# The delta rule's 64 level on alternating PSUM halves, with a select in place of a mask and the block inverse on five turns

## The chip, the cores and the metric

The kernel runs on one core of one Trainium2 chip. The metric is the device time of one execution in microseconds. Before the change the median of three runs is 1168.94 us (1165.80 to 1170.18).

## The reference

A decoder layer in fp32 on x of 4 x 512 x 256: a gated delta-rule attention with its FFN, a cross-attention by autocorrelation, and a mixture of 8 experts, each followed by a layer norm. The change touches the first part only:

```python
n = layernorm(x, ln1_w, ln1_b)
q = l2norm(silu(n @ Wq)); k = l2norm(silu(n @ Wk)); v = silu(n @ Wv)      # 8 heads of 128
beta = sigmoid(n @ Wb); alpha = sigmoid(n @ Wa)
# for each t: S = alpha_t * (S - beta_t * k_t (k_t^T S)) + beta_t * k_t v_t^T ;  o_t = S^T q_t
x = x + o.reshape(b, t, H * V) @ Wo
```

The kernel computes the recurrence in chunks of 128 rows. Inside a chunk the rows depend on each other through a triangular 128x128 matrix per head, built from the products of the keys and the decays between rows; its inverse turns the values into the chunk's updates.

## The kernel before, in words

There are 16 chunks (four per sequence) of 128 rows, with 8 heads each. The stages follow one another; two of them matter.

**The projection stage** (`project_stage`) starts at about 3 us and ends at about 299 us. Its loop runs over n = 0 to 17. In turn n, TensorE projects chunk n in six pieces of 512 columns (L513), and for chunk m = n - 2 it transposes the keys (L538, between pieces 3 and 4) and multiplies them with themselves (L548, after piece 6; "key products"). ScalarE applies silu to each piece and squares q and k after the fourth. VectorE has, in this order, part 0 of the solve, the two copies of the transposed keys (L371), part 1, the sum of the squares (L378) and its addition of a small constant (L383), part 2, and the four products of keys and decays for chunk m (L394, L398; "the products"). POOL takes the power -1/2 (`unit`, L416), multiplies q and k by it (L418), and then in `far` (L423) adds a mask to the decays of the next chunk: 0 where column >= row, -1e30 elsewhere, so that the exponential makes it 0. ScalarE takes that exponential. SP stores all this to DRAM in program order, each store behind a wait.

The triangular matrices are inverted in three levels. The 32x32 diagonal blocks of four chunks are gathered into one tile with the 128 blocks (4 chunks, 8 heads, 4 blocks) on the partitions, and VectorE solves them by 31 steps of back substitution (`solve_steps`, L118 and L121, two instructions with all operands in SBUF; step s works on (s + 1)(31 - s) elements, 31 at first, 256 in the middle, 31 at the end). The blocks come back from DRAM (`load_blocks`); the result and its transpose, which POOL makes (L437), are stored (`store_solved`). Chunks 0 to 3 are solved in turns n = 6 to 9 and chunks 4 to 7 in turns 12 to 15 of this stage, each in 4 turns of 3 parts; chunks 8 to 15 are solved in the delta stage, which has its own `solve_part`. The second solve begins by waiting until both stores of the first have ended.

**The delta stage** (`delta_stage`, from about 300 to 608 us) runs over the 16 chunks. Here TensorE joins the 32x32 inverses to 64x64 (`x32` L783 and L785, `t32` L794, L796, L798) and those to 128x128 (`x64` L805, `t64` L815, "the 64 level"). x64 multiplies 64x64 matrices whose rows lie on partitions 0 to 63 (TOP) and writes all 8 heads to partitions 64 to 127 (LOW) of the bank l64; ScalarE copies them, negated, to y64 (`y64_copy`); t64 multiplies y64 with the lower inverse and writes all 8 heads to TOP of l64; `lt_copy` brings them to the inverse. Both copies are recorded at the helper's line L924. In TensorE's order a turn n is: state product with the keys (L825, not in the first chunk of a sequence), t64(n), query transposes of n + 1 (L759), Wo of n - 1 (L888), the updates (L841, waiting for `lt_copy` and for VectorE's right-hand side L1014), x32(n + 1), key-query products (L771), state products (L858, L867), t32(n + 1), outputs (L879), x64(n + 1). The weights of an fp32 product are loaded and multiplied in two records each. POOL has a `far` here too (L1124), which writes the masked decays to a second tile.

## Time and profile before

| | us |
|---|---|
| median of three runs | 1168.94 |
| profiled execution, its own time | 1174.81 |
| its span (first to last instruction) | 1173.0 |
| TensorE busy in the span | 1006.6 (86%) |
| VectorE | 618.5 (53%) |
| ScalarE | 460.0 (39%) |
| POOL | 379.9 (32%) |
| projection stage | about 3 to 299 |
| delta stage | about 300 to 608 |

Engines are named PE (TensorE), PEld (its weight loads), DVE (VectorE), ACT (ScalarE), POOL (GpSimd) and SP (the queue that issues the DMAs). A matmul's busy time is modelled and overlaps the next one's; where the time of a group matters, it is read from its start to the start of its successor. "PEclk" is the granted clock of TensorE as a share of full speed.

### The profile page before, as it was taken

To read this page: it belongs to the slowest core of one execution; us is meant where nothing else is said; L and a number is where in the kernel's file an instruction comes from. 1 tells how busy PE (TensorE), PEld (TensorE's weight loads), DVE (VectorE), ACT (ScalarE), POOL (GpSimd) and SP (SyncE) were. 2 spreads that over 40 slices of the span, in tenths; PEclk is the share of its full clock that TensorE was granted. 3 is DMA by queue.
4 is the path that set the end of the run, shared out by engine and by line. 5 is a ranking of instruction groups with operands and counts; after the bars stand their busy time and mean duration, and the time that the engine had idled before them with its cause. 6 is when DMAs were issued, how large, how long until landed. Compare 5 with 4: busy or idle time off the path is not lost. (4 is left out here: it accounts for less than half of the span.)

```text
span 1173.0 us, 19182 instructions
## 1 busy us (share of the span) xinstructions
PE 1006.6 (86%) x6743; PEld 794.7 (68%) x6744; DVE 618.5 (53%) x1498; ACT 460.0 (39%) x1007; POOL 379.9 (32%) x253
## 2 busy tenths in 40 slices
PE   5999889784499999999989998698696608999996
PEld 5555545453499999999979997677575505667664
DVE  4233795596178687735422222166877322555554
ACT  4677565453254545545424443144142101212210
POOL 1377457554342533615300001340411050112112
PEclk9999899898599999999989999799897658999998
DMA  5256656556896746556100000950000470101000
GB/s 186 81 222 211 209 165 238 167 190 202 257 285 199 232 140 187 165 172 202 31 1 2 1 1 1 363 173 7 0 0 1 138 257 25 31 29 34 29 29 1
DMA packets 109267, 142.60 MB, mean 122 GB/s; under 512 B 61441, under 2 KB 85252, under 8 KB 107014
## 3 DMA queue, kind: packets, MB, share of 16 engines
q1 hardware_dynamic: 107318, 137.35, 37.0%
q0 software_dynamic: 1872, 4.22, 1.0%
q8 instruction: 49, 0.80, 0.3%
q14 instruction: 28, 0.23, 0.1%
HBM read 91.22 MB, written 51.22 MB: 121 GB/s over the span
## 5 line engine op out<-in xcount | busy, mean ns | idle before, releaser
L513 PE MATMUL pj_p<-pj_w_qkv,pj_n_t 128*128 128x512 f32 x384 | 175.5, 608 | 1.2 <-ACT pj_act L472 1.2
L513 PEld LDWEIGHTS pj_p<-pj_w_qkv,pj_n_t 128*128 128x128 f32 x384 | 73.1, 197 | 82.0 <-issue 78.8
L472 ACT ACTIVATE pj_act<-pj_p 128x512 f32<-128x512 f32 x96 | 54.9, 594 | 87.3 <-PE pj_p L513 87.2
L1959 PE MATMUL ex_h_ps<-expert_w,ex_x_t 128*128 x184 | 86.0, 612 | 1.6 <-issue 1.0
L1978 PE MATMUL ex_y_ps<-ex_w,ex_h_t 128*128 x368 | 85.0, 385 | 2.2 <-DVE ex_h_t L2134 2.2
L1978 PEld LDWEIGHTS ex_y_ps<-ex_w,ex_h_t 128*128 128x128 f32 x368 | 69.4, 193 | 11.7 <-issue 2.9
L416 POOL TENSOR_TENSOR pj_rn<-pj_rn,pj_half 128x16 f32<-128x16 f32 x16 | 46.9, 2929 | 87.1 <-DVE pj_rn L383 86.9
L2134 DVE TENSOR_SCALAR ex_h_t<-ex_ht,ex_b_now 128x128 f32<-128x128 f32 x184 | 49.7, 343 | 35.0 <-PE ex_ht L1970 32.1
L1205 PEld LDWEIGHTS ff_f<-ff_h_t,ffn_W 128*128 128x128 f32 x512 | 62.2, 199 | 2.1 <-ACT ff_h_t L1231 1.3
L1241 ACT ACTIVATE ff_g_t<-ff_f,ffn_b 128x128 f32<-128x128 f32 x128 | 36.6, 368 | 68.0 <-PE ff_f L1205 68.0
L1205 PE MATMUL ff_f<-ff_h_t,ffn_W 128*128 128x128 f32 x512 | 62.4, 282 | 0.9 <-ACT ff_h_t L1231 0.9
L548 PE MATMUL pj_kk<-pj_k_t 128*128 128x128 f32 x256 | 39.9, 321 | 26.4 <-DVE pj_k_t L371 26.4
L548 PEld LDWEIGHTS pj_kk<-pj_k_t 128*128 128x128 f32 x256 | 38.0, 232 | 35.6 <-DVE pj_k_t L371 32.3
L2034 ACT ACTIVATE ex_row<-ex_x_in 128x258 f32<-128x258 f32 x23 | 9.6, 419 | 130.2 <-DVE ex_result L2151 130.2
L888 PE MATMUL dl_o<-ffn_Wo,dl_o_sb 128*128 128x256 f32 x256 | 59.1, 385 | 0.7 <-ACT dl_o_sb L924 0.7
L1124 POOL TENSOR_TENSOR dl_decay<-dl_gb,mask_far 128x1024 f32<-128x1024 f32 x16 | 37.7, 2356 | 66.7 <-DVE dl_attn_t L1029 43.8
L1959 PEld LDWEIGHTS ex_h_ps<-expert_w,ex_x_t 128*128 128x128 f32 x184 | 34.2, 196 | 36.9 <-issue 36.9
L418 POOL TENSOR_TENSOR pj_act<-pj_act,pj_rn 128x2048 f32<-128x2048 f32 x16 | 58.0, 3624 | 1.3
L1216 PE MATMUL ff_f<-ffn_W,ff_g_t 128*128 128x256 f32 x256 | 57.9, 379 | 0.0
L2193 POOL TENSOR_TENSOR ex_rstd<-ex_var,ex_half 128x1 f32<-128x1 f32 x23 | 13.1, 568 | 132.8 <-DVE ex_var L2158 132.8
L378 DVE TENSOR_REDUCE pj_ss<-pj_sq 128x16 f32<-128x2048 f32 x16 | 36.5, 2282 | 33.2 <-ACT pj_sq L479 33.2
L888 PEld LDWEIGHTS dl_o<-ffn_Wo,dl_o_sb 128*128 128x128 f32 x256 | 48.2, 193 | 7.0 <-ACT dl_o_sb L924 0.9
(283 smaller groups left out, 2209.7 us busy)
## 6 DMA issues: line engine op xcount, KB each, us to landing
qkv_dram<-pj_act SPq DMA_DIRECT2D x16, 1536.0 KB, 7.7
pj_decay<-grow_dram SPq DMA_DIRECT2D x16, 512.0 KB, 4.7
kt_dram<-pj_k_t SPq DMA_DIRECT2D x16, 512.0 KB, 6.0
dl_q_in<-qkv_dram SPq DMA_DIRECT2D x16, 512.0 KB, 4.2
dl_gb<-grow_dram SPq DMA_DIRECT2D x16, 512.0 KB, 5.2
dl_k_t<-kt_dram SPq DMA_DIRECT2D x16, 512.0 KB, 6.8
dl_v_in<-qkv_dram SPq DMA_DIRECT2D x16, 512.0 KB, 4.1
expert_w<-in_ffn_W SPq DMA_DIRECT2D x8, 1024.0 KB, 12.2
```

Of the source, the lines that this page charges most:

```text
L416: nc.gpsimd.tensor_tensor(rn[:, u, :], rn[:, u, :], half[:], ALU.pow).then_inc(pow_ready, 1)
L418: nc.gpsimd.tensor_tensor(qk, qk, rn[:, u, :].unsqueeze(2).broadcast_to([P, 2 * H, HD]), ALU.mult).then_inc(unit_ready, 1)
L472: nc.scalar.activation(act[:, n % SLOTS, j * 512:(j + 1) * 512], proj[(6 * n + c) % 4][:], ACT.Silu).then_inc(act_ready, 1)
L513: last = nc.tensor.matmul(proj[(6 * n + c) % 4][:], n_t[:, n, k, :], w_qkv[:, k, j * 512:(j + 1) * 512], start=(k == 0), stop=(k == KD - 1))
L548: last = nc.tensor.matmul(kk[g][:, h, :], k_t[m % 2][:, hh, :], k_t[m % 2][:, hh, :], start=True, stop=True, skip_group_check=True)
L888: last = nc.tensor.matmul(at, o_sb[:, h, :], wo[:, h, :], start=(h == 0), stop=(h == H - 1), skip_group_check=True)
L1124: nc.gpsimd.tensor_tensor(decay[:], gb[n % 2][:], mask_far[:].unsqueeze(1).broadcast_to([P, H, P]), ALU.add).then_inc(far_ready, 1)
L1205: last = nc.tensor.matmul(ps_f1[f // 4][:, f % 4, :], w1[:, k, f * P:(f + 1) * P], h_t[:, k, :], start=(k == 0), stop=(k == KD - 1), skip_ ...
L1216: last = nc.tensor.matmul(ps_f2[:], g_t[:, f, :], w2[:, f, :], start=(f == 0), stop=(f == FT - 1))
L1959: last = nc.tensor.matmul(ps_h[i][:], x_t[:, k, :], w1[:, ds(e, 1), k, i * 512:(i + 1) * 512].rearrange("p o f -> p (o f)"), start=(k == 0 ...
L1978: last = nc.tensor.matmul(ps_y[:], h_t[:, f, :], w2[:, ds(e, 1), f, :].rearrange("p o d -> p (o d)"), start=(f == 0), stop=(f == FT - 1))
L2134: V.tensor_scalar(h_t[:, 4 * i + f, :], ps_ht[i][:, f, :], b1_now[:, 4 * i + f:4 * i + f + 1], 0.0, ALU.add, ALU.max).then_inc(relu_ready, 1)
```

## The change

Four edits:

1. At the 64 level the odd heads of x64 go to TOP of l64 and those of t64 to LOW; even heads stay where they were. Each of the two copies becomes two, one for the even and one for the odd heads, and the semaphores count two per chunk.
2. In both stages `far` is an `affine_select` on POOL with one input, which keeps an element where column - row >= 0 and puts -1e30 elsewhere. The mask, its tile and its load go.
3. The solve of the projection stage is spread over five turns. Its first two parts are empty, the third has steps 0 and 1, and the other four turns have 7, 7, 7 and 8 steps.
4. POOL's transposing copy of the first solve moves from turn 10 to turn 11. `store_solved(0)` is written at the start of turn 12 instead of the end of turn 11, which is the same place of SP's order.

```diff
@@ project_stage, sync @@
-            sp.dma_start(mask_far[:], a["mask_far"]).then_inc(mask_loaded, 16)
...
             for n in range(NT + LAG):
+                if n == 12:
+                    store_solved(0)
...
                 if n in (5, 11):
-                    load_blocks(n // 6)
-                if n in (11, 17):
-                    store_solved(n // 6 - 1)
+                    load_blocks(n // 11)
+                if n == 17:
+                    store_solved(1)
@@ project_stage, vector @@
                 g, turn = divmod(n - 6, 6)
-                if not 0 <= g < 2 or turn > 3:
+                if not 0 <= g < 2 or turn > 4:
                     return
-                lo, hi = (0, 2, 5, 7, 9, 12, 15, 17, 20, 23, 25, 28, BS - 1)[3 * turn + part:3 * turn + part + 2]
+                lo, hi = (0, 0, 0, 2, 4, 7, 9, 11, 14, 16, 18, 21, 23, 26, 28, BS - 1)[3 * turn + part:3 * turn + part + 2]
+                if lo == hi:
+                    return
@@ project_stage, gpsimd @@
-                nc.gpsimd.tensor_tensor(decay[n % DECAYS][:], decay[n % DECAYS][:],
-                                        mask_far[:].unsqueeze(1).broadcast_to([P, H, P]), ALU.add).then_inc(far_ready, 1)
+                nc.gpsimd.affine_select(decay[n % DECAYS][:], decay[n % DECAYS][:], [[0, H], [1, P]], ALU.is_ge, SHUT,
+                                        base=0, channel_multiplier=-1).then_inc(far_ready, 1)
...
-                if n in (10, 16):
-                    pool.wait_ge(step_done, 2 * (BS - 1) * (n // 6))
+                if n in (11, 16):
+                    pool.wait_ge(step_done, 2 * (BS - 1) * (n // 5 - 1))
@@ delta_stage, tensor @@
             def x64(n):
                 pe.wait_ge(lt32_ready, 3 * n + 1)
                 for h in range(H):
-                    last = nc.tensor.matmul(l64[LOW, h, :], a64[n % 2][TOP, h, :], ltop[n % 2][TOP, h, :],
+                    last = nc.tensor.matmul(l64[TOP if h % 2 else LOW, h, :], a64[n % 2][TOP, h, :], ltop[n % 2][TOP, h, :],
...
             def t64(n):
-                pe.wait_ge(y64_ready, n + 1)
+                pe.wait_ge(y64_ready, 2 * n + 2)
                 pe.wait_ge(lt32_ready, 3 * n + 3)
                 if n:
-                    pe.wait_ge(lt_ready, n)
+                    pe.wait_ge(lt_ready, 2 * n)
                 for h in range(H):
-                    last = nc.tensor.matmul(l64[TOP, h, :], y64[LOW, h, :], tinv_t[n % 2][LOW, h, LOW],
+                    last = nc.tensor.matmul(l64[LOW if h % 2 else TOP, h, :], y64[LOW, h, :], tinv_t[n % 2][LOW, h, LOW],
...
@@ delta_stage, scalar @@
             def y64_copy(n):
                 act.wait_ge(x64_done, n + 1)
-                copy(y64[LOW, :, :], l64[LOW, :, :], y64_ready, -1.0)
+                for i, half in enumerate((LOW, TOP)):
+                    copy(y64[LOW, i:H:2, :], l64[half, i:H:2, :], y64_ready, -1.0)
...
-                copy(tinv_t[n % 2][TOP, :, LOW], l64[TOP, :, :], lt_ready)
+                for i, half in enumerate((TOP, LOW)):
+                    copy(tinv_t[n % 2][TOP, i:H:2, LOW], l64[half, i:H:2, :], lt_ready)
@@ delta_stage, gpsimd @@
-                nc.gpsimd.tensor_tensor(decay[:], gb[n % 2][:], mask_far[:].unsqueeze(1).broadcast_to([P, H, P]),
-                                        ALU.add).then_inc(far_ready, 1)
+                nc.gpsimd.affine_select(decay[:], gb[n % 2][:], [[0, H], [1, P]], ALU.is_ge, SHUT,
+                                        base=0, channel_multiplier=-1).then_inc(far_ready, 1)
```

VectorE's order in turn 6 of the projection stage, before. pj_upper is the inverse that grows, pj_blocks the 32x32 blocks, pj_k_t the transposed keys, pj_ss the sums of squares:

```order
L340 MEMSET pj_upper 128x1024
L344 MEMSET pj_upper 128x32
L118 TENSOR_TENSOR pj_outer<-pj_blocks,pj_upper 128x31
L121 TENSOR_TENSOR pj_upper<-pj_upper,pj_outer 128x31
L118 TENSOR_TENSOR pj_outer<-pj_blocks,pj_upper 128x60
L121 TENSOR_TENSOR pj_upper<-pj_upper,pj_outer 128x30x2
L371 COPY pj_k_t<-pj_tk 128x512 x2
L118 TENSOR_TENSOR pj_outer<-pj_blocks,pj_upper 128x87
```

The same turn of the changed kernel, whose lines lie 2 further down:

```order
L373 COPY pj_k_t<-pj_tk 128x512 x2
L380 TENSOR_REDUCE pj_ss<-pj_sq 128x16
L385 TENSOR_SCALAR pj_rn<-pj_ss 128x16
L340 MEMSET pj_upper 128x1024
L344 MEMSET pj_upper 128x32
L118 TENSOR_TENSOR pj_outer<-pj_blocks,pj_upper 128x31
L121 TENSOR_TENSOR pj_upper<-pj_upper,pj_outer 128x31
L118 TENSOR_TENSOR pj_outer<-pj_blocks,pj_upper 128x60
L121 TENSOR_TENSOR pj_upper<-pj_upper,pj_outer 128x30x2
L396 TENSOR_TENSOR pj_a_top<-pj_kk,pj_decay 128x4x2x32
```

The first step, and with it the wait for the blocks, has moved from ahead of the key copies to behind the sum of squares.

ScalarE's order around the 64 level of one chunk in the delta stage, before (dl_l is the bank l64, dl_o the outputs, dl_eg the exponentials of the next chunk):

```order
L924 ACTIVATE dl_o_sb<-dl_o 128x512 x2
L924 ACTIVATE dl_y<-dl_l 64x512
L933 ACTIVATE dl_eg<-dl_gb 128x512 x2
L924 ACTIVATE dl_tinv_t<-dl_l 64x8x64
L924 ACTIVATE dl_q_t<-dl_q 128x512 x2
```

And in the changed kernel:

```order
L925 ACTIVATE dl_o_sb<-dl_o 128x512 x2
L925 ACTIVATE dl_y<-dl_l 64x4x64 x2
L934 ACTIVATE dl_eg<-dl_gb 128x512 x2
L925 ACTIVATE dl_tinv_t<-dl_l 64x4x64 x2
L925 ACTIVATE dl_q_t<-dl_q 128x512 x2
```

The places are the same; each of the two copies of 64x512 has become two of 64x256.

## Rows read from the trace of the kernel before

**Rows 1.** Busy time by stretch, columns as headed; "x" counts instructions.
```profile
core 0: us, PE busy (x) PEld busy (x) DVE busy (x) ACT busy (x) POOL busy (x), PEclk, DMA share, GB/s
49.00:298.00 249.00, 208.82 (x741) 118.02 (x739) 152.87 (x255) 136.38 (x248) 146.06 (x50) 0.93 0.59 198
...
180.95:205.50 24.55, 24.55 (x94) 13.72 (x93) 10.33 (x16) 13.51 (x21) 18.20 (x8) 1.00 0.73 241
322.30:596.90 274.60, 271.94 (x3326) 254.79 (x3326) 179.98 (x347) 138.41 (x322) 107.38 (x60) 0.99 0.58 173
```

**Rows 2.** TensorE's waits, projection stage, then delta: total us, times, longest.
```profile
PE pj_kk L548 <- DVE pj_k_t L371: 26.4, 8, 6.9
...
PE dl_u L841 <- DVE dl_v_in L1014: 0.6, 1, 0.6
```

**Rows 3.** Timeline of TensorE, chunk 7: start, us, engine, line, count [idle before].
```profile
443.67 1.14 PE L805 MATMUL dl_l<-dl_ltop,dl_a 64*64 64x64 f32 x16
...
444.75 2.05 PE L825 MATMUL dl_u<-dl_state,dl_kg_t 128*128 128x128 f32 x16
...
446.73 1.14 PE L815 MATMUL dl_l<-dl_tinv_t,dl_y 64*64 64x64 f32 x16
```

**Rows 4.** Timeline of TensorE, t32 ahead of them and its successor.
```profile
441.06 0.21 PE L794 MATMUL dl_l<-dl_y,dl_tinv_t 32*32 32x32 f32 x1
...
441.57 0.19 PE L798 MATMUL dl_l<-dl_tinv_t,dl_y 32*32 32x32 f32 x1
...
441.69 2.05 PE L879 MATMUL dl_o<-dl_attn_t,dl_y 128*128 128x128 f32 x16
```

**Rows 5.** Timeline, chunk 4, the first of a sequence.
```profile
387.48 1.14 PE L805 MATMUL dl_l<-dl_ltop,dl_a 64*64 64x64 f32 x16
...
389.30 0.91 PE L815 MATMUL dl_l<-dl_tinv_t,dl_y 64*64 64x64 f32 x12 [0.68 <-ACT dl_y L924]
```

**Rows 6.** Groups of the delta stage by shape: busy us, mean ns | idle before.
```profile
L924 ACT ACTIVATE dl_y<-dl_l 64x512 f32<-64x512 f32 x16 | 9.5, 592 | 8.4 <-PE dl_l L805 8.4
...
L924 ACT ACTIVATE dl_y<-dl_l 128x256 f32<-128x256 f32 x16 | 6.1, 384 | 3.6 <-PE dl_l L785 3.6
```

**Rows 7.** VectorE, projection stage: two timeline rows, and a step's group.
```profile
123.76 0.20 DVE L118 TENSOR_TENSOR pj_outer<-pj_blocks,pj_upper 128x31 f32<-128x31 f32 x1 [9.96 <-DMA pj_blocks<-blocks_dram]
...
219.34 0.91 DVE L340 MEMSET pj_upper<- 128x1024 f32 x1 [13.84 <-DMA solved_dram<-pj_lower]
...
L118 DVE TENSOR_TENSOR pj_outer<-pj_blocks,pj_upper 128x255 f32<-128x255 f32 x4 | 1.7, 424 | 0.1
```

**Rows 8.** Timeline of TensorE, key products of turns 6, 10, 11 and 12.
```profile
125.38 3.78 PE L548 MATMUL pj_kk<-pj_k_t 128*128 128x128 f32 x16 [3.20 <-DVE pj_k_t L371]
...
189.06 1.95 PE L548 MATMUL pj_kk<-pj_k_t 128*128 128x128 f32 x16
...
202.03 1.95 PE L548 MATMUL pj_kk<-pj_k_t 128*128 128x128 f32 x16
...
222.09 3.78 PE L548 MATMUL pj_kk<-pj_k_t 128*128 128x128 f32 x16 [6.94 <-DVE pj_k_t L371]
```

**Rows 9.** Timeline of POOL and VectorE in turn 7.
```profile
133.18 3.71 POOL L418 TENSOR_TENSOR pj_act<-pj_act,pj_rn 128x2048 f32<-128x2048 f32 x1
...
133.47 3.66 DVE L118 TENSOR_TENSOR pj_outer<-pj_blocks,pj_upper 128x207 f32<-128x207 f32 x1
...
137.16 2.41 DVE L121 TENSOR_TENSOR pj_upper<-pj_upper,pj_outer 128x207 f32<-128x207 f32 x1
```

**Rows 10.** POOL: the page's group of far, and three timeline rows.
```profile
L1124 POOL TENSOR_TENSOR dl_decay<-dl_gb,mask_far 128x1024 f32<-128x1024 f32 x16 | 37.7, 2356 | 66.7 <-DVE dl_attn_t L1029 43.8
...
130.20 2.91 POOL L416 TENSOR_TENSOR pj_rn<-pj_rn,pj_half 128x16 f32<-128x16 f32 x1 [10.12 <-DVE pj_rn L383]
...
187.04 2.00 POOL L437 COPY pj_lower<-pj_upper 128x1024 f32<-128x1024 f32 x1
...
300.04 0.99 POOL L1110 MEMSET dl_ltop<- 128x512 f32 x2 [16.62 <-POOLq L80]
```

**Rows 11.** SP's last store of the projection stage.
```profile
295.27 0.33 SPq L264 DMA_DIRECT2D solved_dram<-pj_lower  x1
```

More of the change, by code:

```diff
@@ L121, in solve_steps, with project_stage @@
         dve.tensor_tensor(upper[:, 0:i, i:BS], upper[:, 0:i, i:BS], prod, ALU.subtract).then_inc(step_done, 1)
-def project_stage(nc, a, ident, x_rows, scalars, mask_far, scratch):
+def project_stage(nc, a, ident, x_rows, scalars, scratch):
     x_all = x_rows[:, :, 0:D]
@@ L172, in project_stage @@
         x_loaded = [sem(f"x_loaded{i}") for i in range(4)]
-        ln_loaded, wg_loaded, g_loaded, mask_loaded = (
-            sem(c) for c in ("ln_loaded", "wg_loaded", "g_loaded", "mask_loaded"))
+        ln_loaded, wg_loaded, g_loaded = (sem(c) for c in ("ln_loaded", "wg_loaded", "g_loaded"))
         qkv_loaded = [sem(f"w_{c}_loaded") for c in "qkv"]
@@ L422, in far @@
                 pool.wait_ge(gb_loaded[n % DECAYS], 16 * (n // DECAYS + 1))
-                nc.gpsimd.tensor_tensor(decay[n % DECAYS][:], decay[n % DECAYS][:],
-                                        mask_far[:].unsqueeze(1).broadcast_to([P, H, P]), ALU.add).then_inc(far_ready, 1)
-            pool.wait_ge(mask_loaded, 16)
+                nc.gpsimd.affine_select(decay[n % DECAYS][:], decay[n % DECAYS][:], [[0, H], [1, P]], ALU.is_ge, SHUT,
+                                        base=0, channel_multiplier=-1).then_inc(far_ready, 1)
             far(0)
@@ L567, in _, with delta_stage @@
                     key_products(m)
-def delta_stage(nc, a, ident, x_rows, x1_all, scalars, mask_far, ffn_weights, scratch):
+def delta_stage(nc, a, ident, x_rows, x1_all, scalars, ffn_weights, scratch):
     qkv_dram, grow_dram, kt_dram, at32_dram, at64_dram, blocks_dram, solved_dram = (
@@ L832, in solve_rhs @@
                 for g in range(NG):
-                    pe.wait_ge(lt_ready, n + 1)
+                    pe.wait_ge(lt_ready, 2 * n + 2)
                     if not first(n):
@@ L2206, in constants @@
     c = {"ident": np.eye(P), "mask_incl": row <= colm, "mask_strict": row < colm}
-    c["mask_far"] = np.where(row <= colm, 0.0, SHUT)
     c["order"] = np.tile(np.arange(NE, 0, -1), (P, 1))
@@ L2260, in program @@
         with ExitStack() as until_ffn:
-            mask_far = keep(until_ffn, "mask_far", [P, P])
             scalars = keep(until_ffn, "scalars", [P, NT, NSC, H])
-            project_stage(nc, a, ident, x_rows, scalars, mask_far, scratch)
+            project_stage(nc, a, ident, x_rows, scalars, scratch)
             ffn_weights = {name: keep(until_ffn, f"ffn_{name}", shape) for name, shape in FFN_SHAPES.items()}
             x1_all = keep(until_ffn, "x1_all", [P, NT, D])
-            delta_stage(nc, a, ident, x_rows, x1_all, scalars, mask_far, ffn_weights, scratch)
+            delta_stage(nc, a, ident, x_rows, x1_all, scalars, ffn_weights, scratch)
             ffn_stage(nc, ident, x_rows, x1_all, ffn_weights)
```

## The prediction

> **What bounds the kernel now.** I read the busy time by stretch first. Its first row is the projection stage, where TensorE is busy 209 of 249 us; its last row is the delta stage, 272 of 274.6 us at a granted clock of 0.99 [rows 1]. The list of TensorE's waits says the rest. In the projection stage it waits 26.4 us in 8 places, all but nothing of it at the key products (L548) for VectorE's copies of the transposed keys. In the delta stage, once it runs, one wait of 0.6 us goes to a right-hand side [rows 2], and 0.68 us to the copy of the 64 level in each chunk that begins a sequence [rows 5]. So the delta stage gains what TensorE no longer does, and the projection stage gains what VectorE does earlier. The other stages are not touched.
>
> **The 64 level on TensorE.** Each chunk runs x64 and t64, 8 products each, and an fp32 product is two records. Chunk 7's x64 starts at 443.67 and its successor on the engine at 444.75: 1.08 us for 16 records; t64 has the same 16 records in the same 1.14 us of busy time [rows 3]. All eight of a level lie on one quarter of the array (x64: rows TOP, columns LOW), so they run one behind the other, 1.08 / 16 = 67 ns a record with the change of shape. The change puts neighbours on different column halves, with the same rows as source. What that is worth is seen one level below: t32 issues three products in turn, of which two (L794 and L798) take the same 32 rows and write different quarters. Its 48 records start between 441.06 and 441.57, and the next work starts at 441.69 [rows 4]: 0.63 us, 13 ns a record. The 32-wide record alone would take about half of a 64-wide one, 33 ns, so three places run side by side at one place's pace. With two places a level should take half of 1.08, and a little over for the change of shape (the 0.12 us between t32's last start and the next group, half of it counted already): 0.60 us. Gain 0.48 us, say 0.47, for each, 0.94 a chunk; over 15 chunks at full clock 14.1 us. Chunk 0 runs at the low clock, between waits; 0.7 us for it.
>
> Three things take some back. Chunks 4, 8 and 12 have no state product between x64 and t64, so the copy is bare: x64 starts at 387.48, t64 at 389.30 [rows 5], 1.82 us. The one copy of 64x512 (592 ns) becomes two of 64x256; the nearest row is 128x256 at 384 ns [rows 6]. Then 0.60 + 2 x 0.38 + 0.3 of hand-over = 1.66: the pair gains 0.16 instead of 0.47, 3 x 0.3 = 0.9 us less. Elsewhere y64's longer copy lies under the state product and lt's under transposes and Wo; without that cover it would cost 0.18 us each. Chunk 2 waits for VectorE already [rows 2], with no slack, and chunk 6 has the same place in the second solve; were neither to gain, that would be 2 x 0.94, and I take 1.3 us off for the two. Delta stage: 14.1 + 0.7 - 0.9 - 1.3 = **12.6 us less**. Bounds: 0.6 us more (no overlap, three bare copies longer) and 15 less.
>
> Here a page of the Trainium skill speaks against it. TensorEngine Tiling (Array Packing), Instruction Overhead, says that each matmul has about 60 cycles of overhead, so that one of free size 1 takes as long as one of 60. Beside 64 columns that would leave nearly no gain. The trace disagrees: 48 records in 0.63 us [rows 4].
>
> **The solve in the projection stage.** VectorE inverts 32x32 blocks in 31 steps of two instructions, 0.4 us (first) to 0.9 us (middle) a step: 0.20 us for 31 elements, 0.42 for 255, and 0.04 between [rows 7]; 23.3 us for the 31. Without steps a chunk takes VectorE 10.33 / 2 = 5.2 us [rows 1] and TensorE 12.96 (key products 189.06 and 202.03) [rows 8]. Two further costs:
> - POOL locks VectorE's steps out. The step at 133.47 takes 3.66 us because POOL multiplies q and k from 133.18 for 3.71 us; the next takes 2.41 under POOL's far [rows 9]. Against 0.38 us unlocked that is 3.3 + 2.0 = 5.3 us in each chunk whose first part has steps, of which 2.0 belong to far.
> - VectorE idles for data: 9.96 us at 123.76 and 13.84 us at 219.34, with the key copies queued behind [rows 7]. TensorE therefore idles 3.20 and 6.94 us at 125.38 and 222.09 [rows 8].
>
> After, chunks 6 and 12 have nothing in parts 0 and 1; memset and steps 0 and 1 come behind the reduction. TensorE was ready for turn 6's key products at 125.38 - 3.20 = 122.2; in turns without steps the reduction ends 1.5 to 2 us behind their start, here at about 123.9, when the blocks have landed (123.76). So this wait goes. Memset, two steps and the products end chunk 6 on VectorE at 127.5. Chunks 7 to 10 then take 4 x 5.2 + 22.3 for steps + 4 blocks of the lock. SP's order is as before but for the mask load.
>
> The select that replaces far's addition is in no row. Below stands POOL's memset of 1024 elements in two instructions, 0.99 us; above, the two-input addition, 2.36. I take the copy, one input and one output of 1024, 2.00 us; pow, 2.91 us for only 16 elements, shows that the function can cost more than the data [rows 10]. Of the lock then 4.9 us remain, and chunks 7 to 10 take 20.8 + 22.3 + 19.6 = 62.7: VectorE ends chunk 10 at 190.2. Its copies lie 7.4 us ahead of that (two parts of steps 2.9, reduction 2.5, products 1.3, second copy 0.6), so chunk 10's key products start at 182.8 and chunk 11's at 195.8, against 202.03: 6.2 us. VectorE stays the bound, so a halved clock in between costs nothing more.
>
> The second group, counted from chunk 11's key products: the wait for the stores ends at 17.3 as now (219.34 - 202.03), now ahead of the products and not of the copies, which TensorE needs first. Chunk 12 ends on VectorE at 17.3 + 1.3 + 1.0 + 1.3 = 20.9; chunk 13 takes 12.1 (its first part meets only the end of POOL's multiply), chunks 14 and 15 15.9 each, and chunk 16, which now has 8 steps but no reduction and no far, 11.3: 76.1. In the profile this point, at which SP may send chunk 14's blocks, is 13.0 us ahead of the last store's issue at 295.27 [rows 11], at 80.3. Gain 4.2 us; the rest of what chunks 12 to 15 gain is given back to the steps that now stand in the tail. Projection stage: 6.2 + 4.2 = **10.4 us less**. With the select at 0.99 us, seven locked chunks gain 7 more, 17; at 2.36 it is 8.
>
> GPSIMD Engine Reference of the Trainium skill, section 3.1, gives about 12 cycles an element for data-dependent branching; at the 1.2 GHz of its example that is an estimated 10.2 us for 1024 elements, and the sum would be that of the third rival, and worse. The same page's selection table (4.1) has one-input work near line rate. No row shows the select.
>
> In the delta stage the select costs nothing on the path: POOL is busy 107 of 274.6 us [rows 1].
>
> **Sum.** 12.6 + 10.4 = 23.0 us. The profiled execution took 1174.81 us with a span of 1173.0; less 23.0 that is 1151.8. It lies 5.9 above the median of 1168.94, so on the median: **1146 us**.
>
> **Rivals.**
> 1. *No overlap at the 64 level.* For it: both products stream from the same 64 rows into one bank. Against: L794 and L798 do so too, only smaller. Only the projection stage gains and the bare copies lose 0.6: 1168.9 - 10.4 + 0.6 = 1159.
> 2. *The projection stage gives nothing.* The first part has steps in 8 chunks instead of 6, 2 x 5.3 = 10.6 us more of lock, and the tail has the rest. My walk says VectorE has 5 to 7 us to spare in each group's first chunk; if it hasn't, 1168.9 - 12.6 = 1156.
> 3. *The select is slow* (the other side). It locks VectorE's steps in 7 chunks: each us above 2.0 costs 7. It decides from 2.0 + 23 / 7 = 5.3 us. At 7 us it would be 35 - 23 = 12 slower, and POOL with 2.9 + 3.6 + 7 = 13.5 us a chunk would pass TensorE's 12.96 in the 9 chunks without a lock, 5 more: 1186. For it: pow's 2.91 us for 16 elements. Against: it is one pass, and every plain POOL row of 1024 lies at 2.4 or less.
> 4. *The select is fast*, 1 us: 7 us more, 1139.
>
> **Numbers.** Forecast 0.56 (own range 1141 to 1152), first rival 0.10, second 0.14, third 0.07, fourth 0.13. 1138 to 1160 leaves out the third and some of the fourth. 0.5% is 5.8 us, about what a measurement tells from no change: below 1163 lie all but the third and a remainder, 0.91; within 0.03; slower 0.06.
>
> **What would show it.** x64 and t64 from start to the successor's start: 0.6 us right, 1.07 the first rival. Median chunk with a state 18.2 instead of 19.2 us. The bare copies' wait at t64 from 0.7 to 0.8 or 0.9. In the projection stage: no wait of VectorE at the first step of chunk 6, no 6.94 us at chunk 12's key products, but waits of 1 to 3 us at chunks 8 to 10; the select's duration; the last solved store about 10 us earlier. I would be wrong if the wait at L548 stays above 20 us in total, or if TensorE waits for VectorE's right-hand sides in more than chunks 2 and 6 of the delta stage.

## The result, and the profile after

The changed kernel takes 1136.60 us (median of 4 runs, 1136.28 to 1138.18), the kernel before in the same session 1168.07 us (4 runs, 1165.80 to 1170.18). The ratio is 0.973, 95% interval 0.971 to 0.976: 31.5 us faster, where the sum had 23.0. The time lies 1.4 us below the range.

Both profiled executions are cut below at the same two instructions: the first load of the delta stage on SP, and the first product of the FFN stage on TensorE. "Projection" is the time to the first cut, "delta" the time between the cuts, "rest" what follows to the end of the span.

| us | projection | delta | rest | span |
|---|---|---|---|---|
| before | 300.05 | 308.9 | 564.0 | 1173.0 |
| after | 280.9 | 292.3 | 561.3 | 1134.5 |
| difference | -19.2 | -16.6 | -2.7 | -38.5 |

The difference in the span is 7 us more than that of the medians, since the profiled execution of before was a long one (1174.81).

The page of the changed kernel, busy time of each engine in the span, its share and the instructions:

```profile
PE 977.2 (86%) x6743; PEld 768.7 (68%) x6744; DVE 608.2 (54%) x1498; ACT 464.7 (41%) x1039; POOL 340.1 (30%) x253
```

POOL lost 40 us (379.9 before), VectorE 10 (618.5). Busy time by stretch, projection stage and delta stage, columns as in [rows 1]:

```profile
49.00:278.00 229.00, 200.98 (x739) 112.10 (x737) 152.53 (x255) 135.89 (x248) 125.16 (x50) 0.95 0.64 213
303.30:562.00 258.70, 254.84 (x3288) 238.14 (x3287) 168.22 (x344) 140.90 (x346) 90.49 (x61) 1.00 0.62 182
```

The projection stretch has 28.0 us in which TensorE is idle, where [rows 1] have 40.2. POOL's busy time in it fell from 146.06 to 125.16 us.

TensorE's waits in the projection stage (total us, times, longest), against 26.4, 8, 6.9 in [rows 2]:

```profile
PE pj_kk L549 <- DVE pj_k_t L373: 18.7, 7, 11.7
```

and in the delta stage:

```profile
PE dl_l L816 <- ACT dl_y L925: 3.6, 4, 0.9
PE dl_u L842 <- DVE dl_v_in L1017: 1.2, 1, 1.2
```

The first row is the bare copy of chunks 0, 4, 8 and 12, the second the right-hand side of chunk 2.

TensorE at the 64 level of chunk 7, which answers to [rows 3]:

```profile
415.79 0.68 PE L806 MATMUL dl_l<-dl_ltop,dl_a 64*64 64x64 f32 x16
416.40 2.05 PE L826 MATMUL dl_u<-dl_state,dl_kg_t 128*128 128x128 f32 x16
...
418.39 0.68 PE L816 MATMUL dl_l<-dl_tinv_t,dl_y 64*64 64x64 f32 x16
419.00 1.09 PE L760 MATMUL dl_q<-ident,dl_q_in 128*128 128x128 f32 x8
```

From start to the successor's start, x64 takes 0.61 us and t64 0.61 (1.08 for x64 before). Chunk 4, which answers to [rows 5]:

```profile
363.84 0.68 PE L806 MATMUL dl_l<-dl_ltop,dl_a 64*64 64x64 f32 x16
...
365.40 0.68 PE L816 MATMUL dl_l<-dl_tinv_t,dl_y 64*64 64x64 f32 x16 [0.88 <-ACT dl_y L925]
```

The wait for the copy is 0.88 instead of 0.68 us, and the pair of levels starts 1.56 us apart instead of 1.82.

The key products of turns 8 to 12, which answer to [rows 8], and the first of the tail, turn 16's. (The prediction calls turn 11's products "chunk 11's"; turns are meant here.)

```profile
147.12 1.95 PE L549 MATMUL pj_kk<-pj_k_t 128*128 128x128 f32 x16
161.65 2.05 PE L549 MATMUL pj_kk<-pj_k_t 128*128 128x128 f32 x16 [1.40 <-DVE pj_k_t L373]
177.03 2.86 PE L549 MATMUL pj_kk<-pj_k_t 128*128 128x128 f32 x16 [2.15 <-DVE pj_k_t L373]
191.76 1.95 PE L549 MATMUL pj_kk<-pj_k_t 128*128 128x128 f32 x16
204.73 1.95 PE L549 MATMUL pj_kk<-pj_k_t 128*128 128x128 f32 x16
...
262.05 3.78 PE L549 MATMUL pj_kk<-pj_k_t 128*128 128x128 f32 x16 [11.69 <-DVE pj_k_t L373]
```

The wait of 3.20 us in turn 6 and that of 6.94 us in turn 12 are gone; waits of 1.40 and 2.15 us stand in turns 9 and 10, and one of 11.69 us stands in the tail, where nothing but the last keys is left to do.

From turn 10 to turn 11 it takes 14.73 us and not TensorE's 12.96, and there is no wait for VectorE in turn 11. VectorE itself waits there, for the transposed keys:

```profile
186.45 1.29 DVE L373 COPY pj_k_t<-pj_tk 128x512 f32<-128x512 f32 x2 [2.44 <-PE pj_tk L539]
```

TensorE was the bound: behind the wait of 2.15 us the granted clock is 0.51 from 178 to 181.5 us, the 1.2 GHz level.

Turn 7 on POOL, then on VectorE, against [rows 9]:

```profile
126.30 3.61 POOL L420 TENSOR_TENSOR pj_act<-pj_act,pj_rn 128x2048 f32<-128x2048 f32 x1
129.86 1.10 POOL L425 TENSOR_SCALAR_AFFINE_SELECT pj_decay<-pj_decay 128x1024 f32<-128x1024 f32 x1
```

```profile
126.77 3.24 DVE L118 TENSOR_TENSOR pj_outer<-pj_blocks,pj_upper 128x87 f32<-128x87 f32 x1
130.04 1.02 DVE L121 TENSOR_TENSOR pj_upper<-pj_upper,pj_outer 128x87 f32<-128x87 f32 x1
131.10 0.28 DVE L118 TENSOR_TENSOR pj_outer<-pj_blocks,pj_upper 128x112 f32<-128x112 f32 x1
```

The select takes 1.10 us, where the addition took 2.36 [rows 10]. The step under the multiply still takes 3.24 us, since both end together (129.91 and 130.01). The step under the select takes 1.02 instead of about 0.25 us, so the select costs VectorE 0.8 us where the addition cost 2.0.

Not every POOL instruction does this. Just before, in turn 6, POOL takes the power, and a step of VectorE runs beside it in its own time:

```profile
123.32 2.90 POOL L418 TENSOR_TENSOR pj_rn<-pj_rn,pj_half 128x16 f32<-128x16 f32 x1 [5.33 <-DVE pj_rn L385]
```

```profile
124.52 0.20 DVE L118 TENSOR_TENSOR pj_outer<-pj_blocks,pj_upper 128x31 f32<-128x31 f32 x1
```

In all, the 124 step instructions of this stage take 74.2 us on VectorE, against 72.4 before.

SP's last solved store, against [rows 11]:

```profile
275.80 0.43 SPq L262 DMA_DIRECT2D solved_dram<-pj_lower  x1
```

It is issued 19.5 us earlier.

### The profile page after: what moved, and what is told of

Same layout as the page of the kernel before. It is cut to its first block and busy times, and to the rows that moved or that the text cites. A ratio compares the mean times of both kernels' runs of the same rounds, so it can differ in the third digit from the quotient of the medians.

```text
span 1134.5 us, 19244 instructions
## 1 busy us (share of the span) xinstructions
PE 977.2 (86%) x6743; PEld 768.7 (68%) x6744; DVE 608.2 (54%) x1498; ACT 464.7 (41%) x1039; POOL 340.1 (30%) x253
## 3 DMA queue, kind: packets, MB, share of 16 engines
q1 hardware_dynamic: 107174, 137.29, 38.5%
## 5 line engine op out<-in xcount | busy, mean ns | idle before, releaser
L514 PE MATMUL pj_p<-pj_w_qkv,pj_n_t 128*128 128x512 f32 x384 | 172.9, 601 | 0.9 <-ACT pj_act L473 0.9
L2196 POOL TENSOR_TENSOR ex_rstd<-ex_var,ex_half 128x1 f32<-128x1 f32 x23 | 13.1, 569 | 129.1 <-DVE ex_var L2161 129.1
L549 PEld LDWEIGHTS pj_kk<-pj_k_t 128*128 128x128 f32 x256 | 32.9, 204 | 27.6 <-DVE pj_k_t L373 23.5
L1219 PEld LDWEIGHTS ff_f<-ffn_W,ff_g_t 128*128 128x128 f32 x256 | 47.4, 190 | 5.8
L549 PE MATMUL pj_kk<-pj_k_t 128*128 128x128 f32 x256 | 34.4, 291 | 18.7 <-DVE pj_k_t L373 18.7
```

The lines of the kernel that those rows point to most:

```text
L514: last = nc.tensor.matmul(proj[(6 * n + c) % 4][:], n_t[:, n, k, :], w_qkv[:, k, j * 512:(j + 1) * 512], start=(k == 0), stop=(k == KD - 1))
L549: last = nc.tensor.matmul(kk[g][:, h, :], k_t[m % 2][:, hh, :], k_t[m % 2][:, hh, :], start=True, stop=True, skip_group_check=True)
L1219: last = nc.tensor.matmul(ps_f2[:], g_t[:, f, :], w2[:, f, :], start=(f == 0), stop=(f == FT - 1))
```

## The experiments

Eleven kernels ran, each in 3 rounds beside the kernel before. The first four undo or isolate the parts, the next three change one cost each, the last four combine parts. In the table are the median, the ratio to before with its interval, and the stages of the profiled execution.

| kernel | us | ratio | projection | delta | rest |
|---|---|---|---|---|---|
| before | 1168.1 | 1 | 300.05 | 308.9 | 564.0 |
| after | 1136.6 | 0.973 (0.971 to 0.976) | 280.9 | 292.3 | 561.3 |
| e1 alternation | 1156.6 | 0.991 (0.989 to 0.993) | 296.2 | 299.5 | 560.4 |
| e2 select | 1158.9 | 0.992 (0.989 to 0.995) | 289.65 | 306.6 | 562.9 |
| e3 five turns | 1160.6 | 0.993 (0.991 to 0.996) | 290.9 | 310.0 | 560.4 |
| e4 split copies | 1168.2 | 1.001 (0.999 to 1.003) | 296.5 | 312.2 | 563.3 |
| e5 even heads first | 1144.9 | 0.983 (0.979 to 0.987) | 281.0 | 301.3 | 560.6 |
| e6 other placing | 1124.8 | 0.965 (0.963 to 0.966) | 269.2 | 292.8 | 561.0 |
| e7 select twice | 1139.5 | 0.976 (0.974 to 0.978) | 285.0 | 294.4 | 559.5 |
| e8 alternation, select | 1145.5 | 0.982 (0.978 to 0.985) | 289.9 | 293.6 | 558.6 |
| e9 five turns, select | 1151.8 | 0.987 (0.984 to 0.990) | 281.6 | 306.5 | 560.6 |
| e10 placing, mask | 1135.7 | 0.973 (0.970 to 0.976) | 273.5 | 298.4 | 560.5 |
| e11 both placings | 1124.4 | 0.962 (0.959 to 0.966) | 269.7 | 294.3 | 561.2 |

e1 and e4 leave the code of the projection stage as before, but take 296.2 and 296.5 us for it instead of 300.05. So 296.3 is the level that the others are compared with here; what the 4 us are is told under e4. The delta stage has a scatter of its own at its start: from its first load to chunk 0's x64 it takes 14.7 to 16.9 us, with no order by kernel.

### e1: the alternation alone

The 64 level and its copies as in the changed kernel, all else as before.

```diff
-  matmul(l64[LOW, h, :], a64[n % 2][TOP, h, :], ltop[n % 2][TOP, h, :], ...)
+  matmul(l64[TOP if h % 2 else LOW, h, :], a64[n % 2][TOP, h, :], ltop[n % 2][TOP, h, :], ...)
...
+  for i, half in enumerate((LOW, TOP)):
+      copy(y64[LOW, i:H:2, :], l64[half, i:H:2, :], y64_ready, -1.0)
```

> The kernel before with the 64 level alone on alternating PSUM halves (matmuls, split copies, their waits); mask and solve as before. Theory A (two neighbours overlap whichever stage is short): x64 from start to successor 0.61 us as in the changed kernel, 0.94 us less a chunk, less what the bare copies and chunks 2 and 6 keep: 13 to 15 us less than the kernel before. Rival B (most of the changed kernel's unexpected gain of 9 us comes from the delta stage, through fewer stretches at the halved clock): more than 18 us less.

Measured: 1156.6 us, 9.5 less than before beside it (1166.1), so neither theory's number was met. The delta stage gained 9.4 against the profiled execution of before, 10.5 against e3 and 12.7 against e4, which have the same order of products. In the steady state one x64 follows the other after 18.3 us instead of 19.2, and in one place it is the other way round: the third interval (from chunk 2's x64 to chunk 3's) takes 26.4 us instead of 20.0. There VectorE is late. TensorE at chunk 2's updates:

```profile
354.60 3.75 PE L841 MATMUL dl_u<-dl_v_in,dl_tinv_t 128*128 128x128 f32 x16 [3.64 <-DVE dl_v_in L1016]
```

Behind the wait, the stretch from 354 to 364.8 us (PE busy, PEclk, DMA share, GB/s) is at half clock, the 1.2 GHz level, nearly all of the time:

```profile
354.00:364.80 10.80, 10.20 (x77) 0.54 0.47 134
```

Why VectorE is late stands 10 us ahead, on POOL and on VectorE:

```profile
342.33 2.35 POOL L1126 TENSOR_TENSOR dl_decay<-dl_gb,mask_far 128x1024 f32<-128x1024 f32 x1 [3.93 <-DVE dl_attn_t L1031]
344.63 2.08 POOL L1140 TENSOR_TENSOR dl_sdec<-dl_state,scalars 128x1024 f32<-128x1024 f32 x1
```

```profile
343.30 1.66 DVE L118 TENSOR_TENSOR dl_outer<-dl_blocks,dl_upper 128x247 f32<-128x247 f32 x1
344.99 1.99 DVE L121 TENSOR_TENSOR dl_upper<-dl_upper,dl_outer 128x247 f32<-128x247 f32 x1
347.02 2.00 DVE L118 TENSOR_TENSOR dl_outer<-dl_blocks,dl_upper 128x252 f32<-128x252 f32 x1
```

Each of these steps, 0.41 us when alone, ends within 0.3 us of the POOL instruction beside it. The same lock as in [rows 9] is at work in the delta stage, and the faster TensorE has used up the slack that hid most of it: without the alternation this wait is 0.6 (before), 1.7 (e3) and 1.9 us (e4).

### e2: the select alone

```diff
-  nc.gpsimd.tensor_tensor(decay, decay, mask_far broadcast, ALU.add)
+  nc.gpsimd.affine_select(decay, decay, [[0, H], [1, P]], ALU.is_ge, SHUT, base=0, channel_multiplier=-1)
```

> The kernel before with the select alone in both stages in place of the mask's addition. The select takes 1.09 us instead of 2.36, and locks a step for about 0.8 us instead of 2.0. Theory A (the lock is what far costs): six locked chunks of the projection stage, 1.2 us each, and little in the delta stage: 5 to 8 us less. Rival B (far is off the path, only the spread matters): within 2 us of the kernel before.

Measured: 1158.9 us, ratio 0.992, within theory A's 5 to 8 us against the 1166.1 beside it. The projection stage takes 6.7 us less than 296.3, the delta stage 2.3 less than in before. TensorE's waits at the key products fall to

```profile
PE pj_kk L548 <- DVE pj_k_t L371: 19.4, 7, 6.7
```

So the select by itself is worth about as much as the forecast gave for the whole first group (6.2 us). In the delta stage 1.6 us of the gain stand in one interval, from chunk 4's x64 to chunk 5's (16.2 instead of 17.8 us), where before has the half clock from 390.6 to 393.9 us (0.50) and this kernel has not.

### e3: the five turns alone

The solve's list, the turns and POOL's copy as in the changed kernel; mask and 64 level as before.

> The kernel before with the solve's five turns alone, mask's addition kept. Theory A (my walk): chunk 11's key products 5 us earlier than before, the last store of the stage 8 us earlier; 8 us less in time. Rival B (starting late is nearly all that counts and the fifth lock costs little): 12 us less or more. Rival C (the fifth locked part eats the gain): within 3 us.

Measured: 1160.6 us, ratio 0.993, 5.5 us less than before beside it, between theories A and C. TensorE's key products of turns 8 to 11:

```profile
149.09 2.05 PE L550 MATMUL pj_kk<-pj_k_t 128*128 128x128 f32 x16 [1.86 <-DVE pj_k_t L373]
165.37 2.05 PE L550 MATMUL pj_kk<-pj_k_t 128*128 128x128 f32 x16 [3.06 <-DVE pj_k_t L373]
182.02 3.78 PE L550 MATMUL pj_kk<-pj_k_t 128*128 128x128 f32 x16 [3.42 <-DVE pj_k_t L373]
198.06 1.95 PE L550 MATMUL pj_kk<-pj_k_t 128*128 128x128 f32 x16
```

In turn 10 the kernel is still 3.2 and 3.9 us ahead of e1 and e4 (185.25 and 185.94), though turns 7 to 10 now all begin with a locked step. But then it takes 16.04 us to turn 11, where e1 takes 12.96, with the granted clock at 0.54 from 181 to 188.5 us, behind the wait of 3.42 us. So at the end of the first group (198.06) it is where e1 and e4 are with the old placing (198.21 and 198.90). What the five turns gain, 5.4 us of the stage, comes later: chunk 12's wait of 6.9 us is gone, and a part of it returns in the tail (11.7 us before the last but one key products).

### e4: the split of the copies alone

```diff
-  copy(y64[LOW, :, :], l64[LOW, :, :], y64_ready, -1.0)
+  for i in range(2):
+      copy(y64[LOW, i:H:2, :], l64[LOW, i:H:2, :], y64_ready, -1.0)
```

(and the same for `lt_copy`; the products all stay on their quarter.)

> The kernel before, matmuls of the 64 level all on one place as before, but both copies split into even and odd heads of 64x256. Theory A: each pair of copies takes 0.78 us instead of 0.59, which shows only where t64 has no state product ahead (4 chunks, 0.2 us each): 0 to 1.5 us more. Rival B (ScalarE's extra 0.19 us twice a chunk reaches TensorE everywhere): 6 us more.

Measured: 1168.2 us (10 runs), ratio 1.001 (0.999 to 1.003), nearest to theory A. The waits in the delta stage show where the two copies are bare and where VectorE is late:

```profile
PE dl_l L815 <- ACT dl_y L924: 3.0, 4, 0.7
PE dl_u L841 <- DVE dl_v_in L1016: 1.9, 1, 1.9
```

This kernel also gives a second reading of the projection stage of before, and it differs most in one place:

```profile
172.87 2.05 PE L548 MATMUL pj_kk<-pj_k_t 128*128 128x128 f32 x16 [1.50 <-DVE pj_k_t L371]
185.94 1.95 PE L548 MATMUL pj_kk<-pj_k_t 128*128 128x128 f32 x16
```

From turn 9 to turn 10 it takes 13.1 us. In the profile of before the same pair stands at 173.2 and 189.06 [rows 8], 15.8 us, with the granted clock at 0.51 from 172 to 179 us, where e4 has 1.00. TensorE there was ready earlier and waited longer:

```profile
173.22 3.15 PE L548 MATMUL pj_kk<-pj_k_t 128*128 128x128 f32 x13 [3.15 <-DVE pj_k_t L371]
```

The instructions are the same, and VectorE's copies come at about the same time; behind the wait of 3.15 us TensorE stood at the 1.2 GHz level and behind that of 1.50 it did not. One turn earlier it is the other way round: e4 is at half clock from 158 to 161.4 us (0.51) behind a wait of 2.59, e1 from 155.9 to 159.3 (0.53) behind one of 3.38, and before has 1.00 there behind one of 2.47. There the half clock cost nothing, since VectorE set the next key products (16.4 us from turn 8 to turn 9 in all three). The forecast was built on the execution that had it in the place where it counts.

### e5: even heads first

The changed kernel, with the eight heads of x64 and t64 in the order 0, 2, 4, 6, 1, 3, 5, 7, so that the same products on the same halves are no longer issued alternately.

```diff
-  for h in range(H):
+  for h in (0, 2, 4, 6, 1, 3, 5, 7):
```

> The changed kernel, with the heads of x64 and t64 in the order 0, 2, 4, 6, 1, 3, 5, 7: the same halves, but neighbours share one, and only one pair of neighbours differs. Theory A (overlap is between neighbours in the engine's order): x64 from start to successor back to about 1.05 us, and 13 us more than the changed kernel (about 1150). Rival B (the two halves are served in any order, or the gain came from elsewhere, such as the bank's halves being written more evenly): x64 stays near 0.61 us and the time near 1137.

Measured: 1144.9 us, 8.3 more than the changed kernel, between the two theories (one of the four runs took 1152.7); the delta stage is 9.0 us longer. TensorE in chunk 7:

```profile
419.85 0.96 PE L807 MATMUL dl_l<-dl_ltop,dl_a 64*64 64x64 f32 x16
420.74 2.05 PE L827 MATMUL dl_u<-dl_state,dl_kg_t 128*128 128x128 f32 x16
```

0.89 us against 0.61 alternately and 1.08 on one quarter. The 16 records start 58 ns apart up to 420.13 us, and from there two rows of starts run side by side: read so, the first record on the second half starts while 3 of the 8 of the first are still to start. That would mean that TensorE looks past a product that waits for its place, but only a few records ahead; the records do not name the half, and nothing else was run on it. What is shown is that the gain needs the alternating order and not only the two halves. 15 chunks x 2 x 0.28 us = 8.4, the loss measured.

### e6: the solve placed where it is not locked

The changed kernel, with no steps in part 0, the part that runs beside POOL's multiply. The other two parts have 3 or 4.

```diff
-  (0, 0, 0, 2, 4, 7, 9, 11, 14, 16, 18, 21, 23, 26, 28, BS - 1)
+  (0, 0, 0, 3, 3, 6, 10, 10, 13, 17, 17, 20, 24, 24, 27, BS - 1)
```

> The changed kernel with no step of the projection stage's solve in part 0, where POOL's multiply and select lock VectorE: the 31 steps lie 3 in the first turn and then 3 in part 1 and 4 in part 2 of each turn. Theory A (the lock sets the pace of the solve turns): VectorE then needs 5.2 + 6.3 = 11.5 us a chunk, under TensorE's 12.96; the waits at the key products in turns 8 to 10 and 13 to 15 (18.7 us in all with the tail) fall under 10; 6 to 10 us less than the changed kernel. Rival B (the work of the steps itself is too much and the lock falls on other parts): within 2 us of the changed kernel.

Measured: 1124.8 us (1124.73 to 1126.22), ratio 0.965 (0.963 to 0.966), 11.8 less than the changed kernel (10.4 by the two ratios), more than theory A had. Waits in the projection stage, and the first group's key products:

```profile
PE pj_kk L549 <- DVE pj_k_t L373: 8.6, 2, 6.4
```

```profile
146.67 1.95 PE L549 MATMUL pj_kk<-pj_k_t 128*128 128x128 f32 x16
159.63 1.95 PE L549 MATMUL pj_kk<-pj_k_t 128*128 128x128 f32 x16
172.60 1.95 PE L549 MATMUL pj_kk<-pj_k_t 128*128 128x128 f32 x16
...
246.65 3.78 PE L549 MATMUL pj_kk<-pj_k_t 128*128 128x128 f32 x16 [6.38 <-DVE pj_k_t L373]
```

A turn takes 12.96 us, TensorE's own time, through both groups, and VectorE is the bound only in the tail. What is left of the lock in the first group is a step under the select, 1.19 us in turn 9; in turn 12 the first step, which waited for data, still meets the multiply (3.47 us). The same 124 step instructions take 54.1 us instead of 74.2. So the lock, and not the number of steps, set the pace of the changed kernel.

### e7: the select twice in the projection stage

The changed kernel, with a second, identical select behind the first, which changes no element any more.

> The changed kernel with the select of the projection stage done twice on the same tile (the second changes nothing), so POOL has 1.1 us more a chunk there. Theory A (far costs what it locks): 0.8 to 1.1 us in each of seven locked chunks, 5 to 8 us more than the changed kernel. Rival B (only the multiply's lock matters): within 2 us.

Measured: 1139.5 us, 2.9 more than the changed kernel, between the two theories; the projection stage is 4.1 longer, of which 1.15 stand already at turn 6's key products, before the first locked step. POOL and VectorE in turn 9:

```profile
160.92 1.27 POOL L425 TENSOR_SCALAR_AFFINE_SELECT pj_decay<-pj_decay 128x1024 f32<-128x1024 f32 x1
162.33 1.09 POOL L428 TENSOR_SCALAR_AFFINE_SELECT pj_decay<-pj_decay 128x1024 f32<-128x1024 f32 x1
```

```profile
161.27 1.19 DVE L118 TENSOR_TENSOR pj_outer<-pj_blocks,pj_upper 128x252 f32<-128x252 f32 x1
162.50 1.20 DVE L121 TENSOR_TENSOR pj_upper<-pj_upper,pj_outer 128x252 f32<-128x252 f32 x1
```

The second select locks a second step, in six of the seven locked chunks. In turn 7 it doesn't: VectorE is by then at the key copies (132.75), which read PSUM and are not locked. The steps of the stage take 78.7 us instead of 74.2, 0.75 us for each of the six. At turn 10's key products the kernel is 3.6 us behind the changed one, at turn 11's only 1.9, since it waited 1.34 us and not 2.15 in turn 10 and the clock stayed at 1.00 (13.07 us for the turn instead of 14.73).

### e8 and e9: two parts of three

e8 has the alternation and the select with the solve of before; e9 has the five turns and the select without the alternation.

> The kernel before with the alternating 64 level and the select, solve as before. With the alternation alone chunk 2 of the delta stage waited 3.6 us for VectorE (its steps locked by POOL's chain of far and three multiplies) and a stretch at the halved clock followed: 26.4 us between the x64 of chunks 2 and 3 instead of 19.7 in the changed kernel. Theory A (the shorter select unlocks VectorE there): this interval 19 to 20.5 us, delta stage within 1.5 us of the changed kernel's 292.3, time 1143 to 1148. Rival B (that stretch comes from the clock alone and has nothing to do with the select): about 26 again, 1150 or more.

> The kernel before with the solve's five turns and the select, 64 level as before. Theory A: the projection stage ends as in the changed kernel (delta's first load at 281 us), delta stage as with the select alone (307): 1149 to 1152. Rival B (the projection stage's gain needs nothing of the rest, but the two edits overlap there, both gaining on the same lock): first load at 285 or later, 1154 or more.

Measured: 1145.5 and 1151.8 us, both as theory A had them. In the projection stage select and five turns together give 14.7 (e9) to 15.4 us (after), against 6.7 and 5.4 apart. In the delta stage the alternation gives 13.0 us where the select is there (306.6 in e2, 293.6 in e8) and 14.2 from e9 to the changed kernel, but 9.4 to 12.7 without it (e1). TensorE at chunk 2's updates in e8:

```profile
346.98 2.02 PE L841 MATMUL dl_u<-dl_v_in,dl_tinv_t 128*128 128x128 f32 x16 [0.98 <-DVE dl_v_in L1016]
```

The wait is 0.98 instead of 3.64 us, and no half clock follows: the third interval is 19.5 and not 26.4 us.

### e10: the other placing with the mask's addition

e6 with the addition of the mask instead of the select, in both stages.

> The kernel without steps in part 0 (the 3/3/4 placing), but with the mask's addition on POOL instead of the select in both stages. Theory A (all that far costs in the projection stage is the lock on part 0's steps): first load of the delta stage within 1.5 us of 269.2, where it was with the select; in the delta stage chunk 2's wait and its halved clock return, so 1127 to 1133. Rival B (the longer addition also delays POOL's transposing copy, ScalarE's exponentials or the steps of part 1): first load at 273 or later.

Measured: 1135.7 us, as fast as the changed kernel, 10.9 more than e6: 4.3 in the projection stage, 5.6 in the delta stage. That is theory B, the first load at 273.5: the addition also locks steps outside part 0, and the steps take 64.0 us instead of 54.1. In the projection stage the waits are

```profile
PE pj_kk L550 <- DVE pj_k_t L373: 12.8, 3, 8.9
```

against 8.6 in e6. In the delta stage the third interval is again long, 24.1 us, behind a wait of 2.4 us, with the granted clock at 0.51 from 332.9 to 339.7.

### e11: both placings

e6, and in the delta stage's own solve 6 and 2 steps in the two parts instead of 4 and 4.

```diff
-  lo, hi = (0, 4, 8, 12, 16, 20, 24, 28, BS - 1)[...]
+  lo, hi = (0, 6, 8, 14, 16, 22, 24, 30, BS - 1)[...]
```

> The kernel without steps in part 0 of the projection stage's solve and with the select, and in the delta stage the solve's steps 6 in part 0 and 2 in part 1 of a turn (1 in the last part) instead of 4 and 4, since part 1 lies under POOL's chain of select and three multiplies. Theory A: chunk 2's wait for VectorE (1.5 us) goes, nothing else changes: 1 to 3 us less than 1124.8. Rival B (part 0 stands ahead of the attention product, which TensorE then waits for): the same or up to 5 us more.

Measured: 1124.4 us (1122.37 to 1126.90), not to be told from e6. Chunk 2's wait falls from 1.5 to 0.6 us, and the first three intervals take 51.8 us in both. With the select, VectorE is late only in chunk 2 of the delta stage and by about 1 us, so there is nothing left for a better placing there. e6 is the version to keep.

## Why the forecast was wrong, by its own steps

The direction and most of the mechanisms held, and the size fell short: 23.0 us in the sum, 31.5 measured.

**The price of the select failed.** It was taken at 2.00 us from POOL's copy of 1024 elements, between bounds of 0.99 and 2.36 [rows 10], and is 1.09 to 1.28. It ran at the memset's end of the bound. For the stage the correction is 0.91 us for each of the seven locked chunks, 6.4 us. That is the fourth rival, which the text worked out at 1139 and gave 0.13; with pow's 2.91 us as a warning the weight went to the middle of the bounds, though the operation has one input and no function to evaluate. The copy was not a plain one either: L437 reads its tile in transposed order, which may be why it takes 2.00 us; that was not run. The select locks VectorE's step for 0.8 us, less than its own duration, because the step begins after it has.

The Trainium skill's GPSIMD Engine Reference, section 3.1 (12 cycles an element for data-dependent branching), would have made the select an estimated 10.2 us; the 1.10 us measured is the near line rate that section 4.1 gives for one-input work. The transposing copy has one input too and takes 2.00.

**The walk of VectorE was too slow, and its end agrees in part by luck.** It put turn 10's key products at 182.8; less 4 x 0.91 for the four locked chunks that is 179.2, and they start at 177.03. With the addition (4 x 0.36 more than forecast) it is 184.2, and e3 has 182.02. So the walk is about 2.2 us late in both: the four locked chunks take VectorE 57.2 us (126.9 to 184.0) and not the 59.1 that are left of 62.7. For turn 11 the text added TensorE's 12.96, and yet wrote that VectorE stays the bound, so that a halved clock costs nothing more. That step failed: TensorE is the bound there, and half clock makes the turn 14.73 us (16.04 in e3). The two errors offset each other: 192.2 against 191.76 measured, 197.2 against 198.06.

**"In the delta stage the select costs nothing on the path" failed.** The step read POOL's load, 107 of 274.6 us, and not whom POOL locks. e1 against e8 shows 5.9 us in the delta stage, e10 against e6 5.6; without the alternation it is 2.3 (before against e2) and 3.5 (e3 against e9). With the alternation the place is one, the third interval, with 6.9 and 4.1 us of it: POOL's chain ahead of it holds VectorE's solve steps, chunk 2's right-hand side is late by 3.6 us (2.4 in e10), and TensorE then runs 10 us (7) at half clock. The text had foreseen chunk 2 as a place without slack and took 1.3 us off for it and chunk 6. In the changed kernel it cost 0.6 (third interval 19.7 instead of 20.0, where 0.94 was to be had), in chunk 6 nothing (18.2 instead of 19.2).

**The 64 level held.** 0.60 us for a level was forecast and 0.61 measured; 18.2 us for a chunk, 18.3 measured; the bare copy's wait 0.7 to 0.9, 0.88 measured. The first rival (no overlap) is refuted by every chunk, and e4 shows that the split alone gives nothing: 1.001. The bare pair was forecast at 1.66 us and took 1.56. That the stage gained 16.6 and not 12.6 us has two more places beside the select's. The first interval (chunk 0's x64 to chunk 1's) shrank by 1.9 us, where 0.7 was the allowance for chunk 0; but it scatters from 13.6 to 14.7 us in kernels with the same delta stage (the changed one, e6, e7), so the amount isn't certain. The interval from chunk 4's x64 to chunk 5's shrank by 2.4 instead of 0.6: before, e3 and e4 have 17.8 to 17.9 us there, with a stretch at half clock, e2 and e9 (select) have 16.2 without it. The alternation takes the stretch away as well: e1 and e10, which keep the mask, have the changed kernel's 15.4. So 1.6 us of it are half clock that either edit removes, and why it stood there isn't known.

**The solve in the projection stage held in kind.** Turn 6's and turn 12's waits are gone, waits of 1 to 3 us stand in the turns of the first group (1.40 and 2.15, and in e3, with the old price, up to 3.42), and the rest is given back in the tail. The sign "wrong if the wait at L548 stays above 20 us" was not met (18.7), and with the mask it would have been (27.2 in e3). The last solved store was to come about 10 us earlier and came 19.5 earlier: 6.4 for the select, and 2.7 that the walk left out, 0.4 of it up to turn 11. For the rest, turn 16's products end 75.0 us behind turn 11's key products, where the walk with the select's price gives 73.4 (turn 12's first step met POOL's multiply and took 3.40 us, which the walk left out); against that, the 13.0 us that the text carried over from there to the last store are 9.1. From SP's first store of chunk 14's matrix to the last solved store it takes 12.6 us before (282.71 to 295.27) and 9.1 after (266.75 to 275.80); e3 has 9.3. What makes SP slower there before was not run.

**The reference of the sum was off.** The sum was made against the profiled execution, whose projection stage is 3.7 us longer than in e1 and e4. Most of that is the half clock behind turn 9's wait, where these two have full clock: 15.84 us from turn 9 to turn 10 instead of 13.07. So of the 10.3 us from 202.03 to 191.76, 3 to 4 were one execution's own, and as many of the 6.2 us forecast. The text then took off 5.9 us to come from the profiled execution to the median. These 5.9 made the forecast look nearer than its terms were. In the profiled executions the miss is 15.5 us (1151.8 against 1136.3): 8.8 in the projection stage, of which 6.4 are the select; 4.0 in the delta stage; 2.7 in the rest, where the eleven runs scatter between 558.6 and 563.3 with the same code, so it is no effect of the change.

**The rivals.** The second (the projection stage gives nothing) falls with e3 and e9: 5.4 us of the stage from the five turns alone, 14.7 with the select. The third (slow select) falls with the 1.10 us. By their ratios the parts alone give 10.7, 9.6 and 7.7 us, 28 together, and jointly they give 31. The remainder is no more than the intervals of the three parts leave open (2 to 4 us each).

## What to carry to other kernels

A POOL instruction is priced by whom it locks and not by how long it is: the power takes 2.90 us and holds nobody, the select takes 1.10 and holds a step for 0.8. Look at what VectorE has in its order beside it, in every stage, and put VectorE's two-input steps in SBUF where POOL is not at such an instruction before making either faster. That placing was worth 10 to 12 us here, about as much as the largest part of the change.

When one engine is made faster, look up who was just in time before. The place with a wait of 0.6 to 1.9 us (chunk 2) became one of 3.6 us with 10 us of half clock behind it, which made the interval 4 to 7 us longer than with the select (e10, e1).

Make the sum against more than one execution where a stage shows half clock behind a short wait, and ask of each forecast end which engine sets it there, for the turn behind the last wait too.

## What the runs showed of the hardware

- Products of 64x64 on two column halves of the array, from the same rows and into the same bank, run side by side: 0.61 us for 16 records, against 1.08 on one quarter. Issued as two blocks instead of alternately, they take 0.89 us (e5).
- POOL's select of 128x1024 fp32 takes 1.09 to 1.28 us, half the addition of two inputs (2.35) and less than pow on 128x16 (2.90). A copy of the same size in transposed order takes 2.00.
- VectorE's solve steps, which have two inputs and all operands in SBUF, wait for the end of the POOL instruction beside them: 3.24 us under a multiply, 1.99 and 2.00 under sdec and k_in in the delta stage, 1.02 under the select. In the changed kernel each of the 26 steps that start during such an instruction ends 0.05 to 0.28 us behind it. The 33 steps that start during a pow on 128x16 take their own 0.19 to 0.43 us.
- VectorE's copies and products that read PSUM are not held (1.28 us for two copies at 132.75 in e7, beside the select), nor is its sum of squares, which has one input, in SBUF: 2.29 us at 184.72 in e1, 1.3 of them beside far, and 2.28 when alone. The addition of a constant on 128x16, also one input in SBUF, is held: 1.97 us at 48.89 before, beside far, against 0.17.
- A wait of TensorE was often followed by a stretch at half clock, and its length does not say whether: 2.15 us in the changed kernel, then 0.51 from 178 to 181.5 us; 3.15 us in before, then 0.51 from 172 to 179; 3.64 us in e1, then 0.54 for 10.8 us; but 3.06 us in turn 9 of e3, then 1.00 for 7 us, and 1.50 us in turn 9 of e4, then 1.00. In the turn behind, the stretch cost 1.8 us in the changed kernel, 2.9 in before and 3.1 in e3. What decides it was not tested.
